# The second attention's projections as block products of seven parts, the values turned by DMA

## The chip, the cores and the metric

The kernel runs on one core of one Trainium2 chip. The metric is the device time of one execution in microseconds. The core has TensorE (matrix products into PSUM banks), VectorE, ScalarE, GpSimd (POOL in the profile) and SyncE (SP), which starts the transfers; each works through its own queue in order, and they wait for each other by semaphores.

## The reference, cut to what matters

Two layers; this change is about the attention of the second one. With x (2048 tokens of width 512, two batches of 1024) normalized by layer norm, for each of 32 heads of width 128:

```
qkv  = silu(xn @ qkv_w.T)                 # q, k, v: 1024 x 128 per batch and head
scores = (q k^T) * diag_decay             # inside a block
inter  = (q * q_decay) @ kv               # kv: state of 128 x 128 carried over blocks
kv     = kv * block_decay + (k * k_decay)^T v
attn   = scores v + inter                 # then an RMS norm over all heads, weighted by norm_w
out    = (sigmoid(xn @ gate_w.T) * normed) @ out_w.T
```

Ahead of it lie a first layer (attention and a quantized feed-forward) and, beside it, a feed-forward with a router, whose result is added to the same x. Blocks are of 128 tokens in the kernel, not 32; the sums are the same.

## The kernel before, in words

Every product of 32-bit numbers is three matmuls: an operand is split into a 16-bit high part (float16) and the rest (bfloat16), and `passes` gives high x high, high x low and low x high. Making a high part is a cast or copy, making a low part a subtraction.

The kernel has three blocks with a barrier behind each: the first layer (phase_layer0), the second layer's feed-forward (phase_norm1_ffn1, four blocks of 512 tokens) and its attention (phase_attn1, L1089). This one is a loop over 32 heads with two iterations each, one for each batch. Iteration i projects its batch (TensorE `projection`, L1488, eight slots: Q, K, V, G, two halves of 512 tokens each), while it attends for iteration i-1 (`scores`, `update`, `attention`, L1507 to L1543) and multiplies by the output weights for iteration i-2 (`output`, L1545). The matmuls all stand in `group`, L1482, so the profile gives them one line. Q, K and G come out as head width x tokens, 12 matmuls of 512 columns for each half of each; V is made as tokens x head width in 128-column pieces, because `attention` and `update` want it so.

The orders are written out by hand, one for each engine, with two slots of look-ahead at most:

- ScalarE (L1277): SiLU of Q in its bank (L1282) and its high part (L1284), SiLU of K and V into SBUF (L1294), tanh of G (L1286), the values scaled by the key decay (L1305), high parts of scores (L1309), states (L1313), gated results (L1319) and scaled queries (L1323), and the squares into one of two halves of `sq` (L1317).
- VectorE (L1358): low part of Q from its bank (L1362), scaling by q_decay in the bank (L1367), low part again (L1372), mask (L1378), low part of the scores (L1383), states one after another (L1393, L1396), their low part, both operands in SBUF (L1402), gating (L1408, L1411) and eight additions of a bank to y_sum (L1418).
- GpSimd (L1206): high (L1208) and low parts (L1210) of K, V and the scaled V, the weights of the next head (L811, L813; output weights scaled at L823), and the sum of squares (L1230).
- SP (L1162): weights, decays, and the keys turned by DMA (L1175), four transposes an iteration.

In the first layer VectorE's L659 multiplies two tensors of SBUF, and GpSimd's L453 makes low parts 1056 and 512 columns wide. In the feed-forward GpSimd makes the high parts (L913) and adds beta (L918); VectorE finishes a block's rows in `dve_tail` (L871).

The two operations on the queries' bank that the prediction comes back to (L1362, L1367):

```
nc.vector.tensor_tensor(q_lo[:, b, half(n)], bank[n][:], q_hi[:, b, half(n)],
                        ALU.subtract).then_inc(q_lo_done, 1)
nc.vector.tensor_tensor(chunks4(bank[n][:]), chunks4(bank[n][:]),
                        q_decay[:].unsqueeze(1).broadcast_to([P, CPH, CH]), ALU.mult).then_inc(qd_done, 1)
```

## Time and profile before

| | |
|---|---|
| median of 3 runs | 2658.21 us (2658.02 to 2659.32) |
| the profiled execution | 2655.3 us |
| its span, first to last instruction | 2653.5 us |
| mean granted clock of TensorE | 0.993 |
| TensorE / VectorE / ScalarE / GpSimd busy | 96 / 58 / 40 / 51% of the span |
| chain that ended last | TensorE 65%, VectorE 6%, ScalarE 5% |

The first layer takes some 350 us, the feed-forward until 592 us, the loop over heads until about 2608 us; the rest is the last attention, the norm and the output. Matmuls overlap in the profile (a 512-column one is shown with 0.38 us), so their spacing tells more than their length.

### The profile page before, as it was taken

What the parts mean: (1) busy time and instruction counts of PE and PEld (TensorE: products, weight loads), DVE (VectorE), ACT (ScalarE), POOL (GpSimd) and SP (SyncE); (2) the same over time, 40 slices, a digit from 0 to 9 for tenths busy, and PEclk for the clock granted to TensorE, in tenths of its full rate; (3) what the DMA queues carried; (4) which work ended last, traced back from release to release, by engine and by line L of the source; (5) the groups of instructions that cost most, each with busy time, mean ns of one, the idle gap of its engine ahead of it and who ended that gap; (6) DMA issues with size and microseconds to landing.
All of it is one profiled execution on the core that took longest, in us unless ns stands there. A gap on an engine that the chain in (4) does not pass through costs nothing.

```text
span 2653.5 us, 58249 instructions
## 1 busy us (share of the span) xinstructions
PE 2544.8 (96%) x20640; PEld 1526.3 (58%) x20940; DVE 1543.1 (58%) x2641; ACT 1054.9 (40%) x1746; POOL 1342.6 (51%) x1461
## 2 busy tenths in 40 slices
PE   7999989998999999999999999999999999999996
PEld 3444444445666666666666666666666666666664
DVE  8667644446555555555555555555555555555556
ACT  6334522124444444444444444444444444444442
POOL 4343431115555555555555555555555555555554
PEclk9999999999999999999999999999999999999998
DMA  8000000001111111111111111111111111111102
GB/s 251 12 24 21 28 29 1 0 2 38 39 38 38 39 43 44 49 38 39 38 38 38 38 42 42 41 38 38 38 38 38 38 38 40 42 45 48 38 22 72
DMA packets 196820, 107.10 MB, mean 40 GB/s; under 512 B 152080, under 2 KB 169488, under 8 KB 196784
## 3 DMA queue, kind: packets, MB, share of 16 engines
q1 hardware_dynamic: 196784, 106.63, 15.3%
q8 instruction: 22, 0.36, 0.1%
q14 instruction: 14, 0.11, 0.0%
HBM read 68.82 MB, written 4.19 MB: 28 GB/s over the span
## 4 chain that ended last, share of the span: by engine, by line
PE 65%; DVE 6%; ACT 5%; issue 1%; DVEq 0%
PE bank L1482 65%; DVE bank L1367 2%; DVE region L1362 2%; DVE region L1372 2%; ACT region L1284 1%; ACT region L1323 1%; ACT bank L1282 1%; DVE x_sb L1475 0%; DVE y_sum L1418 0%; ACT y_sum L868 0%; DVE st_f L1396 0%; PE bank L1576 0%; DVE bank L1408 0%; DVE g_lo L1411 0%; DVE p_lo L1383 0%
## 5 line engine op out<-in xcount | busy, mean ns | idle before, releaser
L1482 PE MATMUL bank<-xnT_hi,w_hi 128*128 128x512 f16 x1536 | 583.4, 380 | 27.4 <-DVE region L1372 22.6
L1482 PE MATMUL bank<-xnT_hi,w_lo 128*128 128x512 f16 x1536 | 582.8, 379 | 6.9 <-issue 0.2
L1482 PE MATMUL bank<-xnT_lo,w_hi 128*128 128x512 bf16 x1408 | 534.1, 379 | 0.0
L1482 PE MATMUL bank<-w_hi,xnT_hi 128*128 128x128 f16 x2048 | 349.6, 219 | 0.0
L1482 PE MATMUL bank<-w_lo,xnT_hi 128*128 128x128 bf16 x2048 | 349.6, 219 | 0.0
L1482 PE MATMUL bank<-w_hi,xnT_lo 128*128 128x128 f16 x2048 | 349.6, 219 | 0.0
L1208 POOL TENSOR_SCALAR region<-region 128x512 f16<-128x512 f32 x256 | 159.3, 622 | 370.1 <-ACT region L1294 370.1
L1294 ACT ACTIVATE region<-bank 128x512 f32<-128x512 f32 x256 | 152.9, 598 | 476.9 <-PE bank L1482 476.8
L1418 DVE TENSOR_TENSOR y_sum<-bank,y_sum 128x512 f32<-128x512 f32 x512 | 335.5, 686 | 3.8 <-PE bank L1482 3.7
L1210 POOL TENSOR_TENSOR region<-region 128x512 bf16<-128x512 f32 x256 | 297.2, 1161 | 46.1 <-POOL region L1208 45.5
L1482 PEld LDWEIGHTS bank<-xnT_hi,w_hi 128*128 128x128 f16 x1536 | 150.3, 98 | 211.4 <-DVE region L1372 52.3
L1482 PEld LDWEIGHTS bank<-xnT_hi,w_lo 128*128 128x128 bf16 x1536 | 150.4, 98 | 181.6 <-issue 0.5
L1230 POOL TENSOR_TENSOR ssum<-ssum,sq 128x512 f32<-128x512 f32 x128 | 160.7, 1266 | 169.0 <-ACT sq L1317 169.0
L1482 PEld LDWEIGHTS bank<-xnT_lo,w_hi 128*128 128x128 f16 x1536 | 150.5, 98 | 151.5 <-issue 0.8
L1408 DVE SCALAR_TENSOR_TENSOR bank<-gate,bank 128x512 f32<-128x512 f32 x128 | 89.1, 696 | 234.0 <-ACT sq L1317 234.0
L1396 DVE SCALAR_TENSOR_TENSOR st_f<-st_f,decay,bank 128x128 f32<-128x128 f32 x384 | 133.6, 348 | 135.3 <-PE bank L1482 124.0
L1482 PEld LDWEIGHTS bank<-w_hi,xnT_hi 128*128 128x128 f16 x2048 | 200.4, 98 | 14.8
L1482 PEld LDWEIGHTS bank<-w_lo,xnT_hi 128*128 128x128 f16 x2048 | 200.4, 98 | 14.8
L1208 POOL TENSOR_SCALAR vd_hi<-region 128x512 f16<-128x512 f32 x128 | 79.3, 620 | 246.9 <-ACT region L1305 246.9
L1482 PE MATMUL bank<-w_hi,g_lo 128*128 128x512 f16 x512 | 195.2, 381 | 6.7
L1482 PEld LDWEIGHTS bank<-w_hi,xnT_lo 128*128 128x128 bf16 x2048 | 200.4, 98 | 0.0
L1482 PE MATMUL bank<-w_hi,g_hi 128*128 128x512 f16 x512 | 195.1, 381 | 3.2 <-DVE g_lo L1411 2.6
(232 smaller groups left out, 5428.8 us busy)
## 6 DMA issues: line engine op xcount, KB each, us to landing
w_stage<-proj_w_dram SPq DMA_DIRECT2D x128, 256.0 KB, 3.6
w_stage<-out_w_dram SPq DMA_DIRECT2D x32, 256.5 KB, 2.7
w_stage<-w_dram SPq DMA_DIRECT2D x24, 224.0 KB, 2.6
x_sb<-x_dram SPq DMA_DIRECT2D x3, 1024.0 KB, 11.3
region<-gate_q_dram SPq DMA_DIRECT2D x5, 512.0 KB, 9.9
region<-up_q_dram SPq DMA_DIRECT2D x5, 512.0 KB, 9.3
region<-down_q_dram SPq DMA_DIRECT2D x5, 512.0 KB, 4.4
decay<-decay_dram SPq DMA_DIRECT2D x32, 65.0 KB, 1.8
```

The costliest lines, as they stand in the source:

```text
L1208: nc.gpsimd.tensor_scalar(dst_hi, src, 1.0, 0.0, ALU.mult, ALU.add).then_inc(hi_done, 1)
L1210: nc.gpsimd.tensor_tensor(dst_lo, src, dst_hi, ALU.subtract).then_inc(lo_done, 1)
L1230: nc.gpsimd.tensor_tensor(ssum[:, cols], ssum[:, cols], sq[:, half(n)], ALU.add).then_inc(ss_done, 1)
L1282: nc.scalar.activation(src, src, ACT.Silu).then_inc(act_done, 1)
L1294: nc.scalar.activation(dst, src, ACT.Silu).then_inc(act_done, 1)
L1362: nc.vector.tensor_tensor(q_lo[:, b, half(n)], bank[n][:], q_hi[:, b, half(n)], ALU.subtract).then_inc(q_lo_done, 1)
L1367: nc.vector.tensor_tensor(chunks4(bank[n][:]), chunks4(bank[n][:]), q_decay[:].unsqueeze(1).broadcast_to([P, CPH, CH]), ALU.mult).then_inc ...
L1372: nc.vector.tensor_tensor(qd_lo[:, b, half(n)], bank[n][:], qd_hi[:, b, half(n)], ALU.subtract).then_inc(qd_lo_done, 1)
L1396: nc.vector.scalar_tensor_tensor(st_f[:, c + 1, :], st_f[:, c, :], decay[:, CH + 1:CH + 2], u, ALU.mult, ALU.add).then_inc(st_done, 1)
L1408: nc.vector.scalar_tensor_tensor(bank[O_BANK[n]][:], gate[:, b, half(n)], 1.0, bank[O_BANK[n]][:], ALU.add, ALU.mult).then_inc(g_done, 1)
L1418: nc.vector.tensor_tensor(yt, bank[C_BANK[n % 2]][:], yt, ALU.add).then_inc(y_done, 1)
L1482: mm = nc.tensor.matmul(out, w, a, start=start and n == 0, stop=stop and n == len(pairs) - 1)
```

## The change

Q with K and G with V become two units. A unit's weights are cut into 2 x 2 blocks (two matrices by two halves of the 512 inputs), a batch's tokens too (two halves of the inputs by two halves of 512 tokens), and the four results (a matrix for half a batch each) are formed from seven block products instead of eight, after Strassen and Winograd; each is 2 k-tiles x 3 passes = 6 matmuls of 512 columns. It needs three sums of token blocks (and one that replaces a block of xnT) and four sums of weight blocks. The token sums are made once, by GpSimd in the feed-forward (`TokenSums.make`: 18 operations per 512 tokens: ten additions, four casts, four low parts). The weight sums are made by GpSimd per head and unit, the high parts of all seven blocks by ScalarE in one cast of 1792 columns, the low parts by GpSimd in one subtraction.

Products 1, 6, 7 and 4 are accumulated in one bank; ScalarE copies it to SBUF behind 1, 6 and 7, VectorE adds the banks of products 5, 3 and 2 to the copies (`sum_up`). So queries live in SBUF (`q_f`) instead of a bank. V comes out as head width x tokens and is turned by four DMA transposes an iteration; the key decay is put on the keys (GpSimd) instead of the values (ScalarE), and the scaled keys are what is turned. The high parts of K, V and scaled keys move from GpSimd to ScalarE. For space, x is stored to DRAM at the end of each feed-forward block and loaded back for the last sum; probabilities, states, g, ssum and turned values lie in its place; `sq` is one half instead of two. The y_sum is cleared by GpSimd, the last block's rows are finished ahead of iteration 0 instead of inside it, and the loop runs over 30 heads with the last one written out. TensorE's order is: products 1, 5, 6 of Q and K; output tiles 0, 1; products 2, 7; scores; tiles 2, 3; products 4, 3 and the first of G and V; scores, update; product 5; tiles 4, 5; product 6; update; products 2, 7; tiles 6, 7; product 4; attention; product 3; attention. GpSimd's order for a head's first batch is as `odd` below, with the weights' low part (unit G, V) ahead of the keys, the block sums of Q and K in its place, and no output weights.

```diff
+Q, K, V, G = range(4)
+UA, UB, OW = range(3)
+UNIT = ((Q, K), (G, V))
+A11, A12, S4, A22, S1, S2, S3 = range(7)
...
+    def load_unit(self, sp, u, h):
+        for part, m in enumerate(UNIT[u]):
+            sp.dma_start(self.stage[:, 2 * part:2 * part + 2, :].rearrange("p a (k d) -> p (a k) d", d=HD),
+                         self.t["proj_w"][h, :, m]).then_inc(self.loaded[u], 16)
...
+    def sums(self, pool, u, h, turns):
+        w, c, tt = self.stage, 4 * (2 * h + u), self.nc.gpsimd.tensor_tensor
+        hold(pool, self.loaded[u], 32 * (h + 1), turns)
+        tt(w[:, S1, :], w[:, S4, :], w[:, A22, :], ALU.add).then_inc(self.summed, 1)
+        tt(w[:, S3, :], w[:, A11, :], w[:, S4, :], ALU.subtract).then_inc(self.summed, 1)
+        hold(pool, self.summed, c + 1, turns)
+        tt(w[:, S2, :], w[:, S1, :], w[:, A11, :], ALU.subtract).then_inc(self.summed, 1)
+        hold(pool, self.summed, c + 3, turns)
+        tt(w[:, S4, :], w[:, A12, :], w[:, S2, :], ALU.subtract).then_inc(self.summed, 1)
+    def act_hi(self, act, u, h):
+        act.wait_ge(self.summed, 4 * (2 * h + u) + 4)
+        self.nc.scalar.activation(self.hi[:, u], self.stage[:], ACT.Copy).then_inc(self.hi_done[u], 1)
+    def lo_part(self, pool, u, h, turns):
+        hold(pool, self.hi_done[u], h + 1, turns)
+        self.nc.gpsimd.tensor_tensor(self.lo[:, u], self.stage[:], self.hi[:, u], ALU.subtract).then_inc(self.done[u], 1)
...
+    def scale_out(self, pool, h, turns):
         hold(pool, self.loaded[OW], 16 * (h + 1), turns)
+        w = self.ow_stage
+        self.nc.gpsimd.tensor_scalar(w[:, 0:D], w[:, 0:D], w[:, D:D + 1], 0.5, ALU.mult, ALU.mult).then_inc(self.scaled, 1)
...
+    def lo_out(self, pool, h, turns):
+        hold(pool, self.hi_done[OW], h + 1, turns)
+        self.nc.gpsimd.tensor_tensor(self.ow_lo[:], self.ow_stage[:, 0:D], self.ow_hi[:], ALU.subtract).then_inc(self.done[OW], 1)
...
+    def store(self, sp, j):
+        tiles = slice(j * TPB, (j + 1) * TPB)
+        sp.dma_start(self.dram[:, tiles, :], self.x[:, tiles, :]).then_inc(self.last_done if j == NBLK - 1 else self.done, 16)
...
+                xsums.make(pool, j // 2, j % 2, xsum_tmp, pool_turns, up_mm, OT1 * (j + 1))
...
+            block_of_tokens(1)
+            hw.sums(pool, UA, 0, pool_turns)
+            pool.wait_ge(hw.summed, 4)
+            nc.gpsimd.tensor_copy(hw.hi[:, UA], hw.stage[:]).then_inc(hw.hi_done[UA], 1)
+            hw.lo_part(pool, UA, 0, pool_turns)
+            block_of_tokens(2)
+            hw.sums(pool, UB, 0, pool_turns)
+            block_of_tokens(3)
...
+    X_BANK, Z_BANK, Y_BANK = (0, 2), (1, 0), (2, 1)
...
+            def turn_values(i, b, n):
+                hold(sp, v_lo_done, 2 * i + n + 1, sp_turns)
+                for dst, src in ((vT_hi, v_hi), (vT_lo, v_lo)):
+                    sp.dma_start_transpose(dst[:, b, half(n)].rearrange("p (c d) -> p c d", c=CPH),
+                                           src[:, half(n)]).then_inc(vT_in[n], 16)
...
+            def odd(i, h, before=True, more=True):
+                values_lo(i - 1, 1)
+                if before:
+                    squares(i - 2, 1, 1)
+                keys_lo(i, 1, 0)
+                decayed_keys(i, 0, h)
+                keys_lo(i, 1, 1)
+                if more:
+                    hw.lo_part(pool, UA, h + 1, pool_turns)
+                decayed_keys_lo(i, 0)
+                decayed_keys(i, 1, h)
+                decayed_keys_lo(i, 1)
+                hw.scale_out(pool, h, pool_turns)
+                if more:
+                    hw.sums(pool, UB, h + 1, pool_turns)
+                hw.lo_out(pool, h, pool_turns)
+                values_lo(i, 0)
+                squares(i - 1, 0, 0)
...
+            def copy_out(i, u, n, free, want, dst):
+                act.wait_ge(prod_done, prod(i, u, (P1, P6, P7)[n - 1]))
+                wait(act, free, want)
+                nc.scalar.activation(dst, bank[X_BANK[u]][:], ACT.Copy).then_inc(copy_done, 1)
...
+                act.wait_ge(o_done, 2 * a + n + 1)
+                wait(act, ss_done, 2 * a + n)
+                nc.scalar.activation(sq, bank[O_BANK[n]][:], ACT.Square).then_inc(sq_done, 1)
...
+            def iteration(i, b, h, project=True, attend=True, after=True, before=True, more=True):
                 a = i - 1
+                if before:
+                    squares(a - 1, 1)
+                if after:
+                    gates(i - 1, 1 - b, 0)
+                if project:
+                    copy_out(i, UA, FIRST, qd_lo_done, 2 * i, q_f[:, half(1)])
+                if before:
+                    gated_hi(a - 1, 1)
+                if project:
+                    copy_out(i, UA, MIDDLE, qd_lo_done, 2 * i, q_f[:, half(0)])
+                    if b == 0:
+                        hw.act_hi(act, UB, h)
+                    queries(i, 1)
+                    copy_out(i, UA, LAST, kd_lo_done, 2 * i - 1, k_f[:, half(0)])
+                    queries_hi(i, b, 1)
+                if attend:
+                    scores_hi(a, 0)
+                if project:
+                    keys(i, 0)
+                    keys_hi(i, b, 0)
+                    keys(i, 1)
+                    keys_hi(i, b, 1)
+                    if b == 1 and more:
+                        act.wait_ge(prod_done, prod(i, UA, P3))
+                        hw.act_hi(act, UA, h + 1)
+                    queries(i, 0)
+                    copy_out(i, UB, FIRST, g_done, 2 * i - 2, gate[:, b, half(1)])
+                    queries_hi(i, b, 0)
+                if attend:
+                    scores_hi(a, 1)
+                if project:
+                    scaled_queries_hi(i, b, 1)
+                    decayed_keys_hi(i, 0)
+                if attend:
+                    states_hi(a, 0)
+                if project:
+                    copy_out(i, UB, MIDDLE, g_done, 2 * i - 2, gate[:, b, half(0)])
+                if attend:
+                    states_hi(a, 1)
+                if project:
+                    decayed_keys_hi(i, 1)
+                    copy_out(i, UB, LAST, v_lo_done, 2 * i - 1, v_f[:, half(0)])
+                    gates(i, b, 1)
+                    scaled_queries_hi(i, b, 0)
+                    values(i, 0)
+                    if b == 1:
+                        wait(act, c_done, 8 * (i - 1))
+                        hw.act_hi_out(act, h)
+                    values(i, 1)
+                    values_hi(i, 0)
+                if attend:
+                    squares(a, 0)
+                if project:
+                    values_hi(i, 1)
+                if attend:
+                    gated_hi(a, 0)
...
+            def sum_up(i, u, n, dst):
+                if n == C22:
+                    dve.wait_ge(copy_done, copies(i, u, LAST))
+                else:
+                    dve.wait_ge(prod_done, prod(i, u, P2 if n == C11 else P3))
+                src = bank[(Y_BANK if n == C11 else Z_BANK)[u]][:]
+                nc.vector.tensor_tensor(dst, src, dst, ALU.add).then_inc(add_done, 1)
...
+            def queries_lo(i, b, n):
+                dve.wait_ge(qk_hi_done, fours(i, (Q0, Q1)[n]))
+                nc.vector.tensor_tensor(q_lo[:, b, half(n)], q_f[:, half(n)], q_hi[:, b, half(n)],
                                         ALU.subtract).then_inc(q_lo_done, 1)
+            def scaled_queries(i, n, h):
+                if n == 1:
+                    dve.wait_ge(rows_in, 32 * (h + 1))
+                dve.wait_ge(q_lo_done, 2 * i + 2 - n)
+                nc.vector.tensor_tensor(chunks4(q_f[:, half(n)]), chunks4(q_f[:, half(n)]),
+                                        q_decay[:].unsqueeze(1).broadcast_to([P, CPH, CH]), ALU.mult).then_inc(qd_done, 1)
...
+            def iteration(i, b, h, project=True, attend=True, before=True):
+                a, o, ab = i - 1, i - 2, 1 - b
+                attend_head = h if b else (h - 1 if h is not None else HEADS - 1)
+                if before:
+                    gated_lo(a - 1, 0)
+                    gated(a - 1, b, 1)
+                    gated_lo(a - 1, 1)
+                    add_out(o, b, 0)
+                    add_out(o, b, 1)
+                if project:
+                    sum_up(i, UA, C11, q_f[:, half(1)])
+                if attend:
+                    mask_scores(a, 0, attend_head)
+                if project:
+                    sum_up(i, UA, C22, k_f[:, half(0)])
+                if before:
+                    add_out(o, b, 2)
+                if attend:
+                    scores_lo(a, 0)
+                if before:
+                    add_out(o, b, 3)
+                if project:
+                    queries_lo(i, b, 1)
+                    sum_up(i, UA, C12, q_f[:, half(0)])
+                    scaled_queries(i, 1, h)
+                if attend:
+                    mask_scores(a, 1, attend_head)
+                    states(a, 0)
+                    scores_lo(a, 1)
+                if before:
+                    add_out(o, b, 4)
+                    add_out(o, b, 5)
+                if attend:
+                    states_lo(a, 0)
+                if project:
+                    queries_lo(i, b, 0)
+                if attend:
+                    states(a, 1)
+                if project:
+                    sum_up(i, UB, C11, gate[:, b, half(1)])
+                    scaled_queries(i, 0, h)
+                if attend:
+                    states_lo(a, 1)
+                if project:
+                    sum_up(i, UB, C22, v_f[:, half(0)])
+                if before:
+                    add_out(o, b, 6)
+                    add_out(o, b, 7)
+                if project:
+                    scaled_queries_lo(i, b, 0)
+                    scaled_queries_lo(i, b, 1)
+                if attend:
+                    gated(a, ab, 0)
+                if project:
+                    sum_up(i, UB, C12, gate[:, b, half(0)])
...
+            def product(out, u, b, j, onto=False):
+                pairs = [p for kk, x in enumerate(xsums.operands(j, b)) for p in passes(
+                    hw.hi[:, u, j, kk * HD:(kk + 1) * HD], hw.lo[:, u, j, kk * HD:(kk + 1) * HD], *x)]
+                for n, (w, a) in enumerate(pairs):
+                    mm = nc.tensor.matmul(out[:], w, a, start=n == 0 and not onto, stop=n == len(pairs) - 1,
+                                          skip_group_check=onto)
+                return mm
...
+            def product_6(i, b, u):
+                pe.wait_ge(copy_done, copies(i, u, FIRST))
+                product(bank[X_BANK[u]], u, b, S2, onto=True).then_inc(prod_done, 1)
```

## Rows read from the trace of the kernel before

**Rows 1.** The page: busy us, share of the span and instructions of each engine.
```profile
PE 2544.8 (96%) x20640; PEld 1526.3 (58%) x20940; DVE 1543.1 (58%) x2641; ACT 1054.9 (40%) x1746; POOL 1342.6 (51%) x1461
```

**Rows 2.** Windows: first layer and mid-loop; busy us (count) by engine, clock, DMA, GB/s.
```profile
0.00:450.00 450.00, 409.81 (x2130) 197.68 (x2162) 293.83 (x498) 181.90 (x275) 165.82 (x186) 0.99 0.19 54
...
1000.00:2000.00 1000.00, 983.57 (x8816) 623.99 (x8941) 577.37 (x987) 410.50 (x695) 570.65 (x621) 1.00 0.15 38
```

**Rows 3.** Timeline of TensorE: start us, duration us, instruction, xcount.
```profile
592.43 0.38 PE L1482 MATMUL bank<-xnT_hi,w_hi 128*128 128x512 f16 x1 [1.78 <-PEq L893]
...
595.88 0.38 PE L1482 MATMUL bank<-xnT_lo,w_hi 128*128 128x512 bf16 x1
...
1517.18 0.22 PE L1482 MATMUL bank<-w_hi,xnT_hi 128*128 128x128 f16 x1
...
1519.87 0.83 PE L1482 MATMUL bank<-region 128*128 128x128 f16 x12
```

**Rows 4.** The tile q_decay: SP's instruction ahead of each head's load, first and last start.
```profile
L1164 SPq MOVE q_decay<-q_decay_dram x31: 29/29/29, 629.6 to 2520.7; - x31
```

**Rows 5.** Waits, 1000 to 2000 us: us in total, times, longest.
```profile
PEld bank L1482 <- DVE region L1372: 25.5, 32, 0.8
```

**Rows 6.** Groups by line and form: count, busy us, mean ns, idle before.
```profile
L1418 DVE TENSOR_TENSOR y_sum<-bank,y_sum 128x512 f32<-128x512 f32 x512 | 335.5, 686 | 3.8 <-PE bank L1482 3.7
...
L659 DVE TENSOR_TENSOR s<-s,u 128x512 f32<-128x512 f32 x44 | 38.0, 864 | 3.6 <-ACT s L553 3.6
...
L1230 POOL TENSOR_TENSOR ssum<-ssum,sq 128x512 f32<-128x512 f32 x128 | 160.7, 1266 | 169.0 <-ACT sq L1317 169.0
...
L453 POOL TENSOR_TENSOR w_A_lo<-region,w_A_hi 128x1056 bf16<-128x1056 f32 x1 | 2.2, 2185 | 0.1
...
L453 POOL TENSOR_TENSOR w_A_lo<-region,w_A_hi 128x512 bf16<-128x512 f32 x1 | 1.2, 1152 | 0.1
```

**Rows 7.** Timeline, four engines handing the queries and values on.
```profile
1503.50 0.38 PE L1482 MATMUL bank<-xnT_hi,w_lo 128*128 128x512 f16 x1
...
1503.91 0.58 ACT L1282 ACTIVATE bank<-bank 128x512 f32<-128x512 f32 x1 [0.46 <-PE bank L1482]
...
1504.53 0.60 ACT L1284 ACTIVATE region<-bank 128x512 f16<-128x512 f32 x1
...
1505.02 0.71 ACT L1305 ACTIVATE region<-region,decay 128x512 f32<-128x512 f32 x1
...
1505.16 0.69 DVE L1362 TENSOR_TENSOR region<-bank,region 128x512 bf16<-128x512 f32 x1 [0.98 <-ACT region L1284]
...
1505.93 0.62 POOL L1208 TENSOR_SCALAR vd_hi<-region 128x512 f16<-128x512 f32 x1 [2.48 <-ACT region L1305]
...
1506.73 1.15 POOL L1210 TENSOR_TENSOR vd_lo<-region,vd_hi 128x512 bf16<-128x512 f32 x1 [0.18 <-POOL vd_hi L1208]
```

**Rows 8.** Timeline, the states' lo part (st_lo) beside GpSimd, busy and idle.
```profile
1526.37 1.16 POOL L1210 TENSOR_TENSOR region<-region 128x512 bf16<-128x512 f32 x1 [0.18 <-POOL region L1208]
...
1527.01 0.93 DVE L1402 TENSOR_TENSOR st_lo<-st_f,st_hi 128x384 bf16<-128x384 f32 x1 [0.59 <-ACT st_hi L1313]
...
1527.51 0.99 POOL L823 TENSOR_SCALAR w_stage<-w_stage 128x512 f32<-128x512 f32 x1
...
2622.29 0.56 DVE L1402 TENSOR_TENSOR st_lo<-st_f,st_hi 128x384 bf16<-128x384 f32 x1 [0.59 <-ACT st_hi L1313]
```

**Rows 9.** Timeline of GpSimd, feed-forward blocks and the barrier behind them.
```profile
485.36 0.62 POOL L913 TENSOR_SCALAR h_hi<-y_sum 128x512 f16<-128x512 f32 x1 [33.77 <-ACT y_sum L940]
...
565.30 5.38 POOL L918 TENSOR_TENSOR x_sb<-x_sb,y_sum 128x512 f32 x4
...
592.39 1.80 POOL L1232 MEMSET ssum<- 128x2048 f32 x1 [21.71 <-POOLq L893]
```

**Rows 10.** DMA issues: count, KB each, median us to landing.
```profile
w_stage<-proj_w_dram SPq DMA_DIRECT2D x128, 256.0 KB, 3.6
...
kT_hi<-region SPq DMA_TRANSPOSE x128, 2.4
```

830 lines of the change are left out of this document (480 added, 350 removed).

## The prediction

> **What bounds the kernel now.** I read the page's busy shares first, then the windows, the waits of TensorE, and last the timeline. TensorE is busy 96% of the span [rows 1] and 983.57 of 1000 us in the middle of the loop over heads, where ScalarE has 41% and VectorE and GpSimd 57 to 58% [rows 2]. An engine full of matmuls could still be waiting inside them, so the reader is to look at starts: 128x512 matmuls follow each other by 0.2156 us (17 starts, 592.43 to 595.88), and 48 value matmuls of 128x128 take 2.69 us, 0.056 us each [rows 3], at a granted clock of 1.00 [rows 2], the 2.4 GHz level. That leaves no gap. The pair of batches of one head comes back every 63.04 us: 30 heads from 629.6 to 2520.7 us [rows 4]. TensorE's own waiting there is one stop a head on L1372, 25.5 us over 32 of them by its weight loads [rows 5]. Only fewer matmuls can help, and only as long as the others keep up.
>
> **The change: TensorE.** One iteration (one batch of one head) holds now 72 projection matmuls of 512 columns (Q, K, G), 96 of 128 (V), 24 of 512 (output) and 90 small ones (scores 24, update 21, attention 45). By the two spacings: 15.52 + 5.38 + 5.17 + 5.04 = 31.1 us, against 31.52 measured. After it Q with K and G with V are two block products of 7 parts in place of 8, 6 matmuls of 512 columns each: 84 x 0.2156 = 18.11, and the sum is 28.3 us. With no stall a head takes 56.6 us, 6.4 less than 63.04; over 32 heads that is -205 us. This is the floor.
>
> **What the others take on.** ScalarE had 22 operations an iteration and gets 32, 0.49 us from start to start [rows 7], and per head two casts of 1792 columns (3.5 x 0.49 = 1.7 us) and one of 512: some 18 us in 28.3. VectorE loses nothing and gets six sums of a bank and a stored part at 0.69 [rows 6]: about 22 us. GpSimd loses the hi parts and the split of scaled values and gets the scaling of the keys, and per head two subtractions of 1792 columns (512 columns 1152 ns, 1056 columns 2185 [rows 6]: 3.6 us) and eight block sums of 256 (0.66 by the same line): some 20 us. No engine is the bound by its sum. What counts is the order.
>
> **A clean iteration**, laid out by hand from the orders in the diff and the handovers in rows 7: TensorE to ScalarE 0.2 us behind the last issue slot, ScalarE to VectorE 0.03, ScalarE to GpSimd 0.2, GpSimd behind itself 0.18. t = 0 is the first product of Q and K. TensorE ends product six at 3.9, seven at 7.7, four at 11.0, three at 12.3; of G and V five at 16.2, seven at 21.9, four would start at 23.1, and attention ends at 28.3. The copies that six, seven and four wait for come 0.4 us or more early. The tightest chain is: third product, queries' sum, scaling, mask, four states, low parts, three states (21.0 on VectorE), cast of the states, cast of the scaled keys, last copy of G and V at 22.6 for the fourth product at 23.1: 0.5 us to spare.
>
> The second batch of a head has a longer GpSimd queue. From 11.4 (its first keys) it runs key lo 1.16, scaling 1.27 [rows 6], key lo 1.16, weight lo 3.6, scaled lo 1.16, scaling 1.27, scaled lo 1.16 (behind ScalarE at 22.3), out weights 0.62, four sums 2.8, out lo 1.15, value lo 1.16, squares 1.27: the squares end at 30.5, 2.2 into the next iteration. There is one square buffer now where there were two halves, so ScalarE's first operation, the next square, waits for it; gate and first copy are queued behind, and TensorE's sixth product behind that copy: 30.5 + 0.1 + 0.49 x 2 + 0.6 = 32.2 against 28.3 + 2.6 = 30.9. **Stall 1.4 us a head.** Without other losses a head takes 56.6 + 1.4 = 58.0.
>
> **VectorE against GpSimd.** The states' lo part reads two tensors of SBUF. At 2622.29 with GpSimd idle 384 columns took 0.56 us. At 1527.01 they took 0.93: GpSimd's subtraction ran until 1527.53, VectorE's ended 0.41 behind that, at 1527.94, and the GpSimd operation that starts at 1527.51 took 0.99 where a plain scalar operation takes 0.62 [rows 7, 8], ending 0.56 behind VectorE's end. Each holds the other up in full. In the first layer, products of two SBUF tensors on VectorE take 864 ns where sums with a bank take 686 [rows 6], with GpSimd busy 37% [rows 2]. The change takes the queries out of the bank: lo part, scaling and lo part of the scaled ones (two halves each) now read q_f and another tensor of SBUF. Such operations go from 2 to 8 an iteration, all between 11.7 and 27, where GpSimd has hardly a gap.
>
> All eight in full, through the same layout: the first query lo waits for key lo (to 12.5), its scaling for the key scaling (14.4), GpSimd loses 0.65 each time; the states' lo waits for the weight lo (18.9 to 19.8), the next query lo for a scaled lo (1.1). GpSimd's second scaling ends at 23.4 instead of 21.4, the last copy at 24.7: the fourth product stalls 0.9 to 2.2 us, mean 1.5, in each iteration. Squares end at 34.2 of an iteration of 30.35: the sixth product stalls 3.0 us a head. With 0.5 for a first product behind the out weights' cast: 56.6 + 2 x 1.5 + 3.0 + 0.5 = 63.1, what a head costs now.
>
> The Trainium skill, "SBUF — State Buffer", section "Who interferes with whom", has the rule: a VectorE instruction with two SBUF inputs contends with a GpSimd one that reads SBUF, and the loser blocks fully. By that rule the trace agrees (0.93 against 0.56), it speaks against this change, and it would give the full case, near 2660 us, where sums without it give 2502.
>
> Which value? A full wait is some 0.6 us an operation; the first layer's mean loss is 0.18 at 37% busy, about 0.33 scaled to 70%: half. I take the middle of 58.0 and 63.1: **60.6 us a head**, 2.4 less than now, times 31 heads of the loop = -76 us.
>
> **The edges.** The feed-forward block ends in a barrier: GpSimd ended at 570.7 and all start at 592.4, behind TensorE [rows 3, 9]. The token sums add 18 operations per 512 tokens: 10 x 1.2 + 4 x 0.6 + 4 x 1.15 + 18 x 0.18 = 22.2 us, so GpSimd ends at 592.9, hidden by the down products but for 0.5; what comes on top is paid 1:1. Ahead of the third block the first weights are added (2.8 + 2.1 + 3.6), 30.7 us in an idle stretch of 33.77 [rows 9]. The block's tail on VectorE reads two SBUF tensors too. I book +2 us, ends 0 and +8. The first two iterations have 2.8 us less of products each, but the last block's rows are now finished ahead of them (9.5 us) and their copies have no output products to hide behind: -2, ends -6 and +10. The spill of 1 MB, at worst 4 x 3.6 us as 256 KB take [rows 10], lies beside iteration 0 (18 us of products). The last part keeps its chain: 0, ends -3 and +4.
> Transposes go from 4 to 8 an iteration on SP's queue, 2.4 us to land each [rows 10]: 19 of 28 us if none overlap. The turned values leave GpSimd 5 us into an iteration and are wanted at 14: hidden; if not, 1 to 3 us an iteration. Weight loads land 3.6 us behind their release and are wanted 5 us on.
>
> **Sum.** The profiled execution took 2655.3 us (span 2653.5 and 1.8 around it), 2.9 under the median of 2658.2. 2655.3 - 76 + 2 - 2 + 0 = 2579; at the median 2582 us. Differences under 0.2% (5 us) can't be told from none.
>
> **Rivals.**
> *The conflicts are absorbed*, 0.28. For it: waiting VectorE work often isn't on the chain. 58.0 a head, -5.0 x 31 = -156: 2502; with slack for the squares too, the floor, 2458. Against it: rows 8, in both directions.
> *Every conflict counts once*, 0.07: 63.1 a head, 2660.
> *Slower: the held-up chain ends each iteration*, 0.22. Place: VectorE's query lo ahead of the last three states, and GpSimd's second scaling ahead of the last copy of G and V. Price: with the bad order of turns the fourth product stalls 2.2 to 2.6 us and the sixth 3.4: 56.6 + 5 + 3.4 + 0.5 = 65.5, +2.5 x 31 = +76: 2734. It decides once the stalls of a head pass 6.4 us. For it: rows 8 and a slack of 0.5 us; against it: the mean of 864.
> *Values turned too late*, 0.05: updates stall 2 us an iteration on top of 60.6, +1.6 x 31: 2706. Against it: 9 us of slack.
>
> **How the numbers follow.** The forecast has 0.38, its own range 2545 to 2635 (59.5 to 62.3 a head). The range takes in most of the absorbed case and half of the slower one: 2480 to 2705. Faster 0.38 + 0.28 = 0.66; of the 0.07 at 2660, 0.03 within 0.2%; slower 0.04 + 0.22 + 0.05 = 0.31.
>
> **What would show it.** Right: 5376 wide matmuls for the projections in place of 4608 wide and 6144 narrow ones, 0.216 us apart; TensorE idle some 4 us a head, ahead of the sixth product of Q and K in first batches (released by ScalarE) and of the fourth of G and V; query lo and scaling on VectorE at 0.8 to 1.0 us instead of 0.69; GpSimd's subtractions over 1.2. Wrong: those VectorE operations at 0.69 (the absorbed case), waits for an arriving transpose, a granted clock under 0.95 in the loop, or ScalarE as the one without gaps.

## The result and the profile after

The changed kernel takes 2614.8 us (median of 4 runs, 2613.23 to 2619.37), the one before 2658.1 beside it: a ratio of 0.9841, 95% interval 0.9828 to 0.9853. The profiled execution took 2614.34 us with a span of 2612.5, 41.0 less than before. The forecast was 2582 with its own range 2545 to 2635. One execution of a kernel below ("both") took 9857.8 us beside five of 2506 to 2512, for a reason that is not known, and is left out of that kernel's ratio.

Busy shares of the page, after:

```profile
span 2612.5 us, 50034 instructions
PE 2412.5 (92%) x15564; PEld 1260.0 (48%) x15564; DVE 1913.5 (73%) x3023; ACT 1469.3 (56%) x2479; POOL 1641.6 (63%) x1312
```

The windows of the kernel after, the middle of the loop over heads (us, then busy time and count of TensorE, its weight loads, VectorE, ScalarE and GpSimd; granted clock; DMA share; GB/s):

```profile
1000.00:2000.00 1000.00, 940.65 (x6443) 505.27 (x6441) 780.65 (x1204) 637.24 (x1093) 691.98 (x518) 0.99 0.25 58
```

TensorE, 983.57 of 1000 us busy before [rows 2], now has 940.65. The load of q_decay, once a head, gives the period (SP's queue, after):

```profile
L1315 SPq MOVE q_decay<-q_decay_dram x30: 29/29/29, 719.5 to 2502.4; - x30
```

1782.9 us over 29 heads are 61.48 a head, against 63.04 [rows 4]. 31 x 1.56 = 48.4 us were gained in the loop; the span fell by 41.0, so 7.4 us were lost outside it. Where TensorE stops inside one head, its timeline after (start, length, then in brackets the idle time ahead and its releaser):

```profile
1515.25 0.39 PE L1840 MATMUL bank<-xnT_hi,w_hi 128*128 128x512 f16 x1 [0.84 <-ACT region L1486]
1520.70 0.39 PE L1840 MATMUL bank<-xnT_hi,w_hi 128*128 128x512 f16 x1 [0.17 <-DVE gate L1662]
1526.01 0.39 PE L1840 MATMUL bank<-xsum_hi,w_hi 128*128 128x512 f16 x1 [2.55 <-ACT region L1486]
1547.00 0.39 PE L1840 MATMUL bank<-xnT_hi,w_hi 128*128 128x512 f16 x1 [0.17 <-ACT region L1486]
```

In order: the fourth product of G and V in the second batch, the first product of the next head, its sixth product of Q and K, and the fourth of G and V in the first batch. The brackets count from the modelled end of a matmul. From start to start, less the regular 0.2156 or 0.056 us, the four stops are 0.99, 0.33, 2.71 and 0.33: 4.37 us a head. A head without a halved clock is 61.08 us long (1403.85 to 1464.93 between two sixth products), and 61.08 - 4.37 = 56.7 is the matmul work that the prediction counted as 56.6.

**The sixth product's stop, followed back.** Waits of the middle of the loop, after (us in total, times, longest), and the two queues ahead of 1526.01:

```profile
ACT region L1550 <- POOL x_sb L1416: 70.1, 33, 3.7
```

```profile
1523.06 1.25 POOL L1416 TENSOR_TENSOR x_sb<-x_sb,region 128x512 f32<-128x512 f32 x1
```

```profile
1524.35 0.60 ACT L1550 ACTIVATE region<-bank 128x512 f32<-128x512 f32 x1 [3.67 <-POOL x_sb L1416]
1524.85 0.62 ACT L1521 ACTIVATE gate<-gate 128x512 f32<-128x512 f32 x1
1525.36 0.59 ACT L1486 ACTIVATE region<-bank 128x512 f32<-128x512 f32 x1
```

GpSimd adds the squares until 1524.3; ScalarE's next square stands 3.67 us for the one buffer that GpSimd reads, with the gate and the first copy behind it, and TensorE starts at 1526.01 behind the copy.

**The fourth product's stop, followed back**, for the one at 1515.25, on VectorE, GpSimd and ScalarE:

```profile
1509.58 1.47 DVE L1709 TENSOR_TENSOR x_sb<-x_sb 128x512 bf16<-128x512 f32 x1
1510.97 1.64 DVE L1666 TENSOR_TENSOR region<-region 128x512 bf16<-128x512 f32 x1
```

```profile
1512.03 1.72 POOL L1400 TENSOR_TENSOR region<-region,k_decay 128x512 f32<-128x512 f32 x1
```

```profile
1513.67 0.52 ACT L1545 ACTIVATE x_sb<-x_sb 128x384 f16<-128x384 f32 x1 [3.01 <-DVE x_sb L1703]
1514.10 0.61 ACT L1517 ACTIVATE region<-region 128x512 f16<-128x512 f32 x1
1514.62 0.58 ACT L1486 ACTIVATE region<-bank 128x512 f32<-128x512 f32 x1
```

ScalarE waits 3.01 us to cast the states, which VectorE makes behind two long subtractions. The cast of the scaled keys (L1517) and the last copy (L1486) are queued behind. But GpSimd's scaling of those keys also ends only at 1513.75, so with the states alone earlier the stop would be little shorter: the two queues come to it together.

**The conflicts.** Groups by form in the same 1000 us, after (busy us, mean ns, idle ahead):

```profile
L1666 DVE TENSOR_TENSOR region<-region 128x512 bf16<-128x512 f32 x65 | 101.9, 1567 | 0.0
L1673 DVE TENSOR_TENSOR region<-region,q_decay 128x512 f32<-128x512 f32 x65 | 60.2, 926 | 0.0
L1678 DVE TENSOR_TENSOR region<-region 128x512 bf16<-128x512 f32 x64 | 58.0, 945 | 0.0
L1405 POOL TENSOR_TENSOR region<-region 128x512 bf16<-128x512 f32 x64 | 97.2, 1518 | 36.8 <-ACT region L1517 36.8
L1393 POOL TENSOR_TENSOR region<-region 128x512 bf16<-128x512 f32 x66 | 91.3, 1383 | 175.4 <-ACT region L1512 175.4
```

The queries' lo part (L1666) takes 1567 ns, more than twice the 0.69 of a sum with a bank [rows 6]; scaling and second lo part 926 and 945. The mean of the three is 1146 ns, 0.46 us above the 0.69.

**The clock.** The stop of the sixth product is 2.54 to 2.56 us in each of 28 heads from 720 to 2400 us. In 8 of them (the one at 725.85 and, from 849.69 on, every fourth) the matmuls behind it run at half the clock, at the first from the fourth matmul on. Two windows, and TensorE's timeline at the second:

```profile
1526.00:1529.00 3.00, 2.99 (x14) 1.39 (x15) 1.53 (x3) 1.93 (x3) 0.65 (x1) 1.00 0.55 110
1341.00:1344.00 3.00, 2.70 (x7) 1.01 (x8) 0.76 (x2) 0.73 (x2) 0.94 (x1) 0.50 0.54 108
```

```profile
1341.30 0.61 PE L1840 MATMUL bank<-xsum_hi,w_hi 128*128 128x512 f16 x1 [2.54 <-ACT region L1486]
1341.70 0.63 PE L1840 MATMUL bank<-xsum_lo,w_hi 128*128 128x512 bf16 x1
```

The granted 0.50 is the 1.2 GHz level. From 1341.30 to 1710.69 six heads with two such stretches take 369.39 us; with 61.08 for a plain head a stretch costs 1.45 us, with 8 in 28 heads 0.41 a head in the mean: 61.08 + 0.41 = 61.49 against 61.48.

**The 7.4 us outside the loop** lie in the feed-forward stage: the attention's first matmul starts at 599.58 us, where all engines started at 592.4 before [rows 9]. Timelines of VectorE, GpSimd and TensorE, after:

```profile
476.95 3.43 DVE L168 SCALAR_TENSOR_TENSOR y_small<-y_small,y_mv 128x4 f32<-128x4 f32 x1
```

```profile
476.77 3.59 POOL L838 TENSOR_TENSOR w_lo<-w_stage,w_hi 128x1792 bf16<-128x1792 f32 x1
```

```profile
489.58 0.61 PE L1142 MATMUL bank<-xnT_hi,region 128*128 x1 [4.83 <-DVE y_sum L1102]
```

The token sums push the first weights' lo part onto the norm of the block before. An operation of 128x4 elements on VectorE takes 3.43 us and ends within 0.02 us of GpSimd's; the rows behind it are late, TensorE stands 4.83 us, and its next matmul runs at half the clock.

### The profile page after: what moved, and what is told of

Its sections match the earlier page's. It is cut to its first block, busy times and chain, and to the rows that moved or that the text cites. A ratio compares the mean times of both kernels' runs of the same rounds, so it can differ in the third digit from the quotient of the medians.

```text
span 2612.5 us, 50034 instructions
## 1 busy us (share of the span) xinstructions
PE 2412.5 (92%) x15564; PEld 1260.0 (48%) x15564; DVE 1913.5 (73%) x3023; ACT 1469.3 (56%) x2479; POOL 1641.6 (63%) x1312
## 4 chain that ended last, share of the span: by engine, by line
PE 26%; DVE 24%; issue 14%; POOL 7%; ACT 4%; DVEq 1%; POOLq 0%; ACTq 0%
PE bank L1840 17%; PE bank L1832 8%; DVE x_sb L1703 5%; DVE region L1666 4%; DVE y_sum L1726 4%; DVE region L1662 3%; DVE x_sb L1690 2%; DVE x_sb L1709 2%; DVE region L1673 2%; ACT region L1517 2%; POOL x_sb L1416 2%; POOL v_lo L1410 1%; POOL w_stage L828 1%; ACT region L1486 1%; DVE bank L1685 1%
## 5 line engine op out<-in xcount | busy, mean ns | idle before, releaser
L1840 PE MATMUL bank<-xnT_hi,w_hi 128*128 128x512 f16 x1024 | 390.3, 381 | 46.4 <-ACT region L1486 38.7
L1840 PE MATMUL bank<-xnT_hi,w_lo 128*128 128x512 f16 x1024 | 389.4, 380 | 0.0
L1840 PE MATMUL bank<-xsum_hi,w_hi 128*128 128x512 f16 x768 | 295.1, 384 | 81.8 <-ACT region L1486 81.8
L1832 PE MATMUL bank<-ow_hi,x_sb 128*128 128x512 f16 x1024 | 351.6, 384 | 4.1 <-DVE x_sb L1720 3.5
L838 POOL TENSOR_TENSOR w_lo<-w_stage,w_hi 128x1792 bf16<-128x1792 f32 x64 | 230.0, 3594 | 118.8 <-ACT w_hi L834 118.7
L1840 PE MATMUL bank<-xsum_hi,w_lo 128*128 128x512 f16 x768 | 295.1, 384 | 0.0
L1840 PE MATMUL bank<-xsum_lo,w_hi 128*128 128x512 bf16 x768 | 295.1, 384 | 0.0
L1400 POOL TENSOR_TENSOR region<-region,k_decay 128x512 f32<-128x512 f32 x128 | 204.8, 1600 | 11.3 <-POOL region L1393 10.7
L1486 ACT ACTIVATE region<-bank 128x512 f32<-128x512 f32 x256 | 151.3, 591 | 98.2 <-PE bank L1840 97.0
L1666 DVE TENSOR_TENSOR region<-region 128x512 bf16<-128x512 f32 x128 | 197.3, 1541 | 0.0
L1832 PE MATMUL bank<-ow_lo,x_sb 128*128 128x512 bf16 x512 | 196.1, 383 | 0.0
L1416 POOL TENSOR_TENSOR x_sb<-x_sb,region 128x512 f32<-128x512 f32 x128 | 162.1, 1266 | 15.9 <-ACT region L1550 15.9
```

The source lines that it names most:

```text
L838: self.nc.gpsimd.tensor_tensor(self.lo[:, u], self.stage[:], self.hi[:, u], ALU.subtract).then_inc(self.done[u], 1)
L1400: nc.gpsimd.tensor_tensor(chunks4(k_f[:, half(n)]), chunks4(k_f[:, half(n)]), k_decay[:].unsqueeze(1).broadcast_to([P, CPH, CH]), ALU.mult ...
L1416: nc.gpsimd.tensor_tensor(ssum[:, cols], ssum[:, cols], sq, ALU.add).then_inc(ss_done, 1)
L1486: nc.scalar.activation(dst, bank[X_BANK[u]][:], ACT.Copy).then_inc(copy_done, 1)
L1666: nc.vector.tensor_tensor(q_lo[:, b, half(n)], q_f[:, half(n)], q_hi[:, b, half(n)], ALU.subtract).then_inc(q_lo_done, 1)
L1832: mm = nc.tensor.matmul(out, w, a, start=start and n == 0, stop=stop and n == len(pairs) - 1)
```

## Experiments

The head's period of each run comes from the same row as above (first and last of 30 loads, 29 heads).

| kernel | median us | ratio to before, 95% interval | head us |
|---|---|---|---|
| changed | 2614.8 | 0.9841 [0.9828, 0.9853] | 61.48 |
| two square buffers | 2521.5 | 0.9486 [0.9474, 0.9498] | 58.34 |
| copy earlier | 2616.9 | 0.9843 [0.983, 0.9856] | 61.47 |
| both | 2510.1 | 0.9439 [0.9426, 0.9451] | 58.01 |
| both, sum earlier | 2613.1 | 0.984 [0.9827, 0.9854] | 61.42 |
| both, sum earlier in second batches | 2518.0 | 0.947 [0.9457, 0.9483] | 58.26 |
| changed, two writes | 2515.0 | 0.9466 [0.9453, 0.9479] | 58.38 |
| changed, three writes | 2818.9 | 1.0614 [1.0599, 1.0628] | 68.27 |
| both and sum earlier, three writes | 2584.5 | 0.9726 [0.9713, 0.9739] | 60.47 |
| both, two writes | 2498.7 | 0.9402 [0.9389, 0.9415] | 57.73 |
| changed, no token sums | 2609.4 | 0.9821 [0.9808, 0.9835] | 61.43 |
| changed, six products of Q and K | 2656.0 | 0.9997 [0.9988, 1.0006] | 62.78 |

**1. Two square buffers.** (To make room, the norm's small tensor moves into the place of another one.)

```
-    sq = place([P, BLK])
+    sq = place([P, BLK]), sb("sq_b", [P, BLK])[:]
-                wait(act, ss_done, 2 * a + n)
-                nc.scalar.activation(sq, bank[O_BANK[n]][:], ACT.Square).then_inc(sq_done, 1)
+                wait(act, ss_done, 2 * a + n - 1)
+                nc.scalar.activation(sq[n], bank[O_BANK[n]][:], ACT.Square).then_inc(sq_done, 1)
```

> A second buffer for the squares, so that ScalarE's next square does not wait for GpSimd to have added the one before it; no work is added or taken out. Theory 1 (the stop ahead of the sixth product of Q and K in first-batch iterations is GpSimd's queue seen through the one square buffer): that stop falls from 2.6 us to under 0.6, the head from 61.5 to 59.0 to 60.0 us, the time from 2615 to 2530 to 2575 us. Theory 2 (VectorE and GpSimd hold each other up, and the iteration as a whole is as long as their queues): the stop moves to another product, the head shortens by under 0.5 us and the time is 2600 to 2615 us.

2521.5 us, 93 less than the changed kernel and a little past the good end of theory 1; theory 2 is out. TensorE no longer stops ahead of any sixth product (no such row from 720 to 2400 us); what is left of one head is the same small stops as before, in its timeline:

```profile
1533.29 0.39 PE L1842 MATMUL bank<-xnT_hi,w_hi 128*128 128x512 f16 x1 [0.83 <-ACT region L1488]
1538.72 0.39 PE L1842 MATMUL bank<-xnT_hi,w_hi 128*128 128x512 f16 x1 [0.16 <-DVE gate L1664]
```

The head falls by 3.14: the stop of 2.71 and the 0.41 for the clock make 3.12.

**2. The copy earlier, alone and with two squares.**

```
+                    copy_out(i, UB, LAST, v_lo_done, 2 * i - 1, v_f[:, half(0)])
                     ...
                     states_hi(a, 1)
                     ...
                     decayed_keys_hi(i, 1)
-                    copy_out(i, UB, LAST, v_lo_done, 2 * i - 1, v_f[:, half(0)])
```

> On ScalarE the last block's copy of the gates and values goes ahead of the rounding of the later states and of the later decayed keys. If the stop ahead of the fourth product of G and V (0.84 us in the second batch, 0.17 in the first) is the order of ScalarE's own queue: it goes, the head falls by 0.4 to 1.0 us and the time to 2583 to 2603 us. If it comes from the decayed keys, which GpSimd multiplies late, the copy leaves the queue free but the seventh product and the states are late next: 2608 to 2618 us. If the states rounded later hold up the attention: slower, 2620 to 2635 us.

> The two square buffers and the earlier copy together. If both stops are separate, the gains add: 2500 to 2560 us, and TensorE's idle time ahead of products falls from 3.6 to under 1 us per head. If one cause (queues that are too long) stands behind both, the sum is no better than the better of the two alone, within 6 us.

Alone it gives nothing. The stops of the fourth product are gone, so they were ScalarE's order, but another wait took over the time. TensorE's timeline in this kernel:

```profile
1520.57 0.39 PE L1841 MATMUL bank<-xnT_hi,w_hi 128*128 128x512 f16 x1 [1.16 <-DVE gate L1663]
1525.88 0.61 PE L1841 MATMUL bank<-xsum_hi,w_hi 128*128 128x512 f16 x1 [2.54 <-ACT region L1486]
```

The first product of a head now stands 1.16 us for VectorE's last sum, and behind the sixth product's stop the clock is halved in 15 of 28 heads, not 8. A head without a halved clock is 60.72 us long (850.78 to 911.50), 0.36 less than before this edit, and the more frequent half clock takes that back. So the time lies in the range of the second reading, but not by its reason. With two squares 11 us more come: 2510.1, the best kernel of this study that computes all, 148 us under the kernel before. One stop a head is left in its timeline:

```profile
1530.61 0.39 PE L1843 MATMUL bank<-xnT_hi,w_hi 128*128 128x512 f16 x1 [1.18 <-DVE gate L1665]
```

**3. VectorE's last sum earlier**, in every iteration and then in second batches alone (there with `if b == 1` at the new place and `b == 0` at the old).

```
                 if project:
+                    sum_up(i, UB, C12, gate[:, b, half(0)])
                     scaled_queries_lo(i, b, 0)
                     scaled_queries_lo(i, b, 1)
                 if attend:
                     gated(a, ab, 0)
-                if project:
-                    sum_up(i, UB, C12, gate[:, b, half(0)])
```

> The kernel with two square buffers and the earlier copy, and on VectorE the last sum of each iteration (the gates' first half) goes ahead of the two subtractions of the scaled queries and of the gating, which nobody waits for as early. If the stop of 1.2 us per head ahead of an iteration's first product is only this order: it goes, the head falls from 58.0 to 56.9 to 57.2 us and the time from 2510 to 2475 to 2485 us. If VectorE now stands waiting for the third product with the subtractions behind it and the attention's scaled queries come late: 2505 to 2530 us.

> The kernel with two square buffers and the earlier copy, and VectorE's last sum moved ahead as before, but in second-batch iterations alone, where the third product ends 5 us before VectorE comes to it. If the loss of the move in both batches came of VectorE standing before the sum with the gating behind it (first batch): here no such wait, the stop of 1.2 us ahead of the first product goes, and the time falls from 2510 to 2475 to 2500 us. If it came of the gating's delay itself, by 0.6 us for the sum that now stands ahead of it: ScalarE's rounding of the gated block is late and the sixth product stops: 2510 to 2570 us.

The first takes all the gain back: 2613.1. The direction was foreseen, the size not (2505 to 2530). VectorE's timeline in that kernel, then ScalarE's:

```profile
1515.02 0.69 DVE L1665 TENSOR_TENSOR gate<-bank,gate 128x512 f32<-128x512 f32 x1 [1.12 <-PE bank L1842]
1515.63 1.91 DVE L1681 TENSOR_TENSOR region<-region 128x512 bf16<-128x512 f32 x2
1517.46 0.68 DVE L1718 SCALAR_TENSOR_TENSOR bank<-gate,bank 128x512 f32<-128x512 f32 x1
```

```profile
1518.17 0.60 ACT L1556 ACTIVATE x_sb<-bank 128x512 f16<-128x512 f32 x1 [1.65 <-DVE bank L1718]
```

VectorE stands for the third product with the gating behind it; ScalarE stands for the gated block with the first copy behind it; TensorE stops ahead of the sixth product in both batches (2.59 us in the second, 1.41 in the first), 32 times in 1000 us by its waits:

```profile
PE bank L1842 <- ACT region L1488: 63.9, 32, 2.6
```

In second batches alone the time is 2518.0, 8 us more than without the move and at the low end of the second reading: the stop of 1.18 us is gone, and one of 1.41 stands in its place, ahead of the sixth product of the next head's first batch. The delay of the gating is enough.

**4. The conflict by itself.** Sixteen 512-column operations a section (the line numbers are this kernel's), four where the form is 1792 wide.

> None of the reference's computation is done and the output is zeros; the sections time 512-column operations by themselves and beside one another. If VectorE and GpSimd keep each other from SBUF: a subtraction of two SBUF operands takes VectorE about 0.6 us with GpSimd idle and 1.1 us or more beside GpSimd's subtractions, GpSimd's goes from 1.15 to 1.6 us, a subtraction with one operand in PSUM is as long beside GpSimd as alone, and writes by GpSimd alone leave VectorE's at 0.6. If instead the long operations in the kernel come of the shapes or of general contention for SBUF: no pair differs from the single ones by over 10%, or ScalarE's copies lengthen VectorE's operations as well.

Groups of the whole run, which takes 251.4 us:

```profile
L196 DVE TENSOR_TENSOR v<-x 128x512 bf16<-128x512 f32 x16 | 9.7, 685 | 8.6 <-DMA x<-x_dram 8.6
L135 POOL TENSOR_TENSOR g<-x 128x512 bf16<-128x512 f32 x16 | 19.6, 1262 | 12.2 <-DVE v L196 12.2
L200 DVE TENSOR_TENSOR v<-x 128x512 bf16<-128x512 f32 x16 | 25.7, 1679 | 19.8 <-POOL g L135 19.8
L139 POOL TENSOR_TENSOR g<-x 128x512 bf16<-128x512 f32 x16 | 26.8, 1707 | 0.1
L204 DVE TENSOR_TENSOR v<-x 128x512 bf16<-128x512 f32 x16 | 9.7, 685 | 16.4 <-POOL g L146 16.4
L212 DVE TENSOR_TENSOR v<-ps,x 128x512 bf16<-128x512 f32 x16 | 9.7, 682 | 0.0
L233 DVE CAST v<-x 128x512 bf16<-128x512 f32 x16 | 5.5, 419 | 7.8 <-POOL g L174 7.8
L238 DVE CAST v<-x 128x512 bf16<-128x512 f32 x16 | 21.4, 1413 | 0.0
```

VectorE alone 685 ns, GpSimd alone 1262; side by side 1679 and 1707, one pair every 1.61 us. Beside GpSimd's writes (L204) VectorE keeps its 685, with one operand in PSUM (L212) its 682, both beside the other engine at work; ScalarE's copies changed nothing either (685 and 615). A cast of one SBUF operand, though, goes from 419 to 1413 (L238). The Trainium skill, "SBUF — State Buffer", section "Who interferes with whom", says that two SBUF inputs contend with a GpSimd instruction that reads SBUF and not with one that only writes, and that a cast on VectorE can contend as well; the rows agree with all three.

**5. The conflict taken out of the kernel.** GpSimd writes where it subtracted, multiplied or added, each write waiting for the one before it.

```
-                nc.gpsimd.tensor_tensor(k_lo[:, b, half(n)], k_f[:, half(n)], k_hi[:, b, half(n)],
-                                        ALU.subtract).then_inc(k_lo_done, 1)
+                hw.fills(pool, pool_turns, 0, hw.nth(i, (2, 4)[n]), k_lo[:, b, half(n)], FILLS).then_inc(k_lo_done, 1)
...
+            nc.gpsimd.memset(dst, 0.01).then_inc(s, 1)
```

> The changed kernel with GpSimd's 512-column operations and its long subtractions of weights in the attention each replaced by two writes of the same size, so keys_lo, the decayed keys, their lower parts, values_lo, the sums of squares and the weights' lower parts are not computed; writes keep VectorE from nothing, and an operation takes about its undisturbed 1.15 us. GpSimd's sums of weights stay as they are. Theory 2 as the prediction priced it (the conflicts lengthen the sixth product's stop from 1.4 to 3.0 us and make the fourth's): the sixth product's stop is 1.0 to 1.8 us, the fourth's gone, the head 58.0 to 59.0 us, the time 2507 to 2540 us. If conflicts only lengthen operations with slack behind them: the stops stay, 2600 to 2618 us.

> As the run with two writes, but three for each 512-column operation, so that an operation of GpSimd takes 1.5 to 1.8 us, the held-up time or a little more, while VectorE runs undisturbed (the same parts are not computed). It tells which of the two queues the stops come through. If the sixth product's stop is GpSimd's queue: it stays at 2.3 to 3.5 us, and only the fourth product's stop goes; head 60.3 to 62 us, time 2580 to 2630 us. If VectorE's length makes both stops: the time is that of the run with two writes, within 10 us.

> The kernel of the earlier sum (two square buffers, the earlier copy, the sum moved) with three writes for each 512-column operation of GpSimd, which leaves the same parts out: VectorE undisturbed, GpSimd as long as now or longer. If the conflicts cost only through the stops: the time is that of the kernel with the earlier sum, within 5 us, and 58 to 60 us less per thousand stay VectorE's alone. If they still cost TensorE time: faster by over 10 us.

> The kernel with two square buffers and the earlier copy, with GpSimd's 512-column operations and its long subtractions of weights each replaced by two writes (the same parts are not computed as in the runs of writes before). If the conflicts cost time only through the sixth and fourth products' stops, which are gone there: the time is that kernel's, 2500 to 2515 us. If VectorE's length makes the stop ahead of the first product that is left: 1.2 us per head less, 2465 to 2480 us.

Two writes follow one another so that an operation takes 1.15 us, GpSimd's undisturbed time for a subtraction. (A scaling or a sum of squares takes 1.27, and the long subtraction 3.6 where its two writes take 3.3, so the queue ahead of the squares is some 0.6 us shorter here than with the real operations undisturbed: an estimate from these durations.) The time is 2515.0, 99.8 us less than the changed kernel's and inside the range of theory 2 as priced. The waits of the middle of the loop in that kernel have one stop of TensorE a head, 1.56 us by the brackets and 1.73 from start to start, ahead of the sixth product:

```profile
PE bank L1863 <- ACT region L1509: 26.5, 17, 1.6
```

The prediction had 1.4 for that case. Three writes make an operation 1.83 us (0.15 of it waiting each time for the write before), longer than the held-up 1.2 to 1.6. The 20 operations a head that are replaced then cost GpSimd 20 x 0.68 = 13.6 us more, and the head takes 9.9 us more: 2818.9, far above the 2580 to 2630 foreseen. The fourth product's stops, which were to go, have grown with the sixth's. The one in a first batch (the second batch's is 1.94), and the sixth product's at the start of the next head:

```profile
1509.51 0.39 PE L1863 MATMUL bank<-xnT_hi,w_hi 128*128 128x512 f16 x1 [2.24 <-ACT region L1509]
1552.99 0.39 PE L1863 MATMUL bank<-xsum_hi,w_hi 128*128 128x512 f16 x1 [3.87 <-ACT region L1509]
```

VectorE ran nearly undisturbed in both runs: the queries' lo part took 682 and 818 ns, the scaling 681 in both. What was left came beside the sums of weights that GpSimd still made (the scaled queries' lo part 959 and 868). So a longer GpSimd queue makes both stops by itself. Three writes overshoot the held-up time, so how much of the changed kernel's stops is GpSimd's length and how much VectorE's is not shown by these two runs alone. The third run, meant to test this on the best kernel, stands on the one with the sum earlier, which turned out slow: its 29 us less than that one show that VectorE's delays count where its last sum is early, and nothing more can be read from it. On the kernel with both edits two writes give 2498.7, 11.4 us less than its 2510.1 (stop ahead of the first product 0.90 for 1.18): between the two expectations. With the queue's stop gone, all the conflicts together are worth 11 us. In the changed kernel they are worth 99.8, and the second buffer 93.3: either one, taken out alone, gives back nearly the whole, since the conflicts lengthen GpSimd's queue and the single buffer hands that on to TensorE.

**6. Token sums out, and less work for TensorE.**

```
-                xsums.make(pool, j // 2, j % 2, xsum_tmp, pool_turns, up_mm, OT1 * (j + 1))
+                if j == 0:
+                    for part in range(2):
+                        nc.gpsimd.memset(xsums.sum[part][:], 0.01).then_inc(xsums.step, 1)
```

> The changed kernel without the sums of token blocks and without the rewriting of the early block, which GpSimd makes in the feed-forward stage; constants stand in their place, so the second attention's operands are other numbers. If the rest outside the heads (7 us longer than before) is the price of these sums at the stage's end: it falls by 5 to 9 us, time 2606 to 2610 us. If the first two iterations make it: no change, 2612 to 2618 us.

```
-                product(bank[Z_BANK[u]], u, b, S1)
+                if u == UB:
+                    product(bank[Z_BANK[u]], u, b, S1)
```

> The changed kernel with the fifth product of Q and K left out, 6 matmuls or 1.3 us of TensorE work per iteration, so queries and keys lack one block product. If iterations of the first batch are set by GpSimd's queue through the squares, the missing work becomes a longer stop there and only the second batch's iterations shorten: the head by 0 to 1.5 us, time 2570 to 2615 us. If TensorE's work sets the iteration and the stops are added to it: the head by 2.6 us, time 2530 to 2540 us.

Without the sums 2609.4, 5.4 us less, in the range of the first reading. VectorE's same small operation takes its short time, there is no stop of 4.83 us, and the attention's first matmul starts 6.7 us earlier:

```profile
477.43 0.16 DVE L168 SCALAR_TENSOR_TENSOR y_small<-y_small,y_mv 128x4 f32<-128x4 f32 x1
```

```profile
592.85 0.38 PE L1842 MATMUL bank<-xnT_hi,w_hi 128*128 128x512 f16 x1 [1.78 <-PEq L1000]
```

With 1.3 us of matmuls less in each iteration the time is 2656.0: 41 us **more**. Neither reading had that. TensorE's timeline, two windows behind it, and one behind the stop at 1168.16:

```profile
1544.27 0.61 PE L1840 MATMUL bank<-xsum_hi,w_hi 128*128 128x512 f16 x1 [3.86 <-ACT region L1486]
```

```profile
1545.50:1547.00 1.50, 1.50 (x5) 0.61 (x4) 0.00 (x0) 0.00 (x0) 0.00 (x0) 0.50 0.58 116
1551.00:1560.00 9.00, 9.00 (x70) 5.15 (x69) 7.62 (x11) 6.54 (x12) 5.96 (x4) 1.00 0.18 58
1168.20:1170.90 2.70, 2.70 (x7) 0.99 (x8) 0.69 (x1) 0.39 (x1) 0.60 (x1) 0.50 0.50 99
```

The work left out came back as idle time: in the first batch in full (a stop of 3.86 for 2.55, as the queue's reading had it), in the second as a new stop of 0.77 ahead of the sixth product, 0.9 from start to start, so a head gained only 0.4. And the longer stop was followed, in each of 28 heads, by a stretch at the 1.2 GHz level, where a matmul takes twice the time: from 2.7 us long (1168.2 to 1170.9) to 5.5 (1544.3 to 1549.8). The granted clock of the 10 us behind five such stops in a row is 0.70, 0.83, 0.85, 0.71 and 0.83, which is 1.5 to 3.0 us lost, 2.2 in the mean. From a plain head: 61.08 - 0.4 + 2.2 = 62.9, measured 62.78.

## Why the prediction was right, and where not

- **TensorE's work**: right. The page has 1024 x 3 + 768 x 3 = 5376 wide matmuls in the projections, and 56.7 us of work a head where 56.6 was counted.
- **Place and cause of the stops**: right. The sixth product of Q and K stops in first batches, released by ScalarE, behind the one square buffer and GpSimd's queue; that is shown by the run with two buffers, which removes this stop alone. The price of 1.4 without conflicts (1.3 by its own terms, 32.2 less 30.9) measured 1.73 with GpSimd undisturbed; with conflicts, forecast 3.0 in full, it is 2.71. The fourth product stops behind both of the chains that were named, VectorE's states and GpSimd's scaled keys. The small stop of the first product is there too, 0.33 for 0.5, but behind VectorE's last sum and not behind the out weights' cast.
- **The choice of the middle**, step "Which value?": 4.0 us of stops a head (60.6 less 56.6), measured 4.37. The total was near partly by luck. The queries' lo part takes 1567 ns, not 0.8 to 1.0, more than even a full wait of 0.6 gives; the scaling and second lo part lose 0.24 and 0.26, less than the half; the three lose 0.46 in the mean, between half and full. The sixth product's stop is near the full case (2.71 of 3.0), the fourth's are not (0.99 and 0.33, not 1.5 twice). The argument leaned on a mean of the first layer and could not tell these apart. One reading behind it was too strong as well: GpSimd's 0.99 us operation was set beside 0.62, but the same operation undisturbed has a median of 0.69 in the kernel after, so GpSimd lost 0.30 there.
- **The clock**, missed: no term stood for it. 0.41 us a head here, some 13 us in all, and the whole sign of the run with six products.
- **The edges**, mis-sized: +2 and -2 were booked, +7.4 came, at the end of the feed-forward. The step that failed is the one that let GpSimd's first weights lie "in an idle stretch" at no cost to others: they met VectorE's norm. Of the 7.4, 7.15 stand before the attention's first matmul, and the run without the sums gave 5.4 back. The range given for this term, up to +8, held it.
- **Sum**: -76 in the loop was -48.4, the edges +7.4 and not 0: 2655.3 - 48.4 + 7.4 = 2614.3, the profiled execution. The median is 0.5 above that, where the forecast had added 2.9. It missed by 33 us, inside its own range: 61.48 a head is 0.9 above the 60.6, of which the clock is 0.4 and the stops 0.4.
- **A reading of the kernel before**: its stop on L1372 comes once an iteration, not once a head (32 times in the 15.9 heads of 1000 us). Nothing in the sum hung on it.
- **The rivals**: the conflicts were not absorbed (99.8 us without them), nor did the held-up chain pass 6.4 us of stops; no wait for a turned value is among the waits. As a fact of the change, not of its idea, 104.7 us of gain lay in the single square buffer and in the place of one copy.

## What to carry to other kernels

When a change takes work from the bound engine, look at the head of each helper's queue before counting the gain: one reused buffer between two in-order queues cost 93 us here, more than twice what the change brought. Move an operation forward only after asking what it will wait for and who stands behind it; each of three reorderings moved a stop to another product, and one of them paid, only with the second buffer. Less work for TensorE is no gain where it becomes idle time, and can be a loss through the clock.

## What the runs showed of the hardware

- A halved clock for about 3 us followed the 2.54 to 2.56 us stop in 8 of 28 heads and in 15 of 28 of the kernel with the earlier copy; 2.7 to 5.5 us of it followed the 3.83 to 3.86 us stop of the run with six products in all 28. Stops of 1.94 us and less in the loop were followed by full speed; of the 29 stops of 2.23 to 2.24 us in the run with three writes, 2 were followed by half the clock.
- A VectorE operation of 4 columns took 3.43 us in place of 0.16 beside a GpSimd subtraction of 1792 columns (3.59), and ended with it: there the wait went by the other's length.
- Streams of conflicting operations on both engines take turns: one pair in 1.61 us, where the two alone take 0.61 + 1.22 = 1.83 from start to start.
